# First router and the last batch's attention output reordered around the first expert loop

## The chip, the cores and the metric
One Trainium2 chip, all 8 cores, each working alone on 4 of the 32 batches with a copy of all weights. The metric is the device time of the slowest core in microseconds (us), the median of the runs. Engines in the profile: PE (TensorE matmul), PEld (its weight loads), DVE (VectorE), ACT (ScalarE), POOL (GpSimd), SP (SyncE, which only issues DMAs here).

## The reference
A residual stream `x` of 32 batches, 128 tokens of width 128, goes through four stages:

```python
x = x + tanh(g_xattn[0]) * L0_xattn(layernorm(x), ctx)      # 16 heads of 8, rotary angles, 77 context rows
x = x + tanh(g_ffn[0])   * L0_ffn(layernorm(x))             # spiking mixture of experts, below
x = x + tanh(g_xattn[1]) * L1_xattn(layernorm(x), ctx, ctx)  # one head of 128
x = x + tanh(g_ffn[1])   * L1_ffn(layernorm(x))             # 8 SwiGLU experts of 341, top 4, and a shared one

# L0_ffn: 8 experts, top 2
cont = sigmoid(inputs @ W_enc + b_enc) @ W_s2c + b_s2c       # 64 wide
probs = softmax(cont @ Wr + br); topk, renormalised -> gate
h = relu(einsum('tm,emh->eth', cont, W1) + b1)
y = einsum('eth,ehm->etm', h, W2) + b2
expert_out = einsum('etm,te->tm', y, gate)
decoded = sigmoid(expert_out @ W_c2s + b_c2s) @ W_dec + b_dec
return layernorm(decoded) * ln_g + ln_b
```

## The kernel before
Each core has four batches in two groups of two (group 0 is batches 0 and 1, group 1 is batches 2 and 3). The engines' instruction streams are written out by hand, one block for each engine, and run in the order in which they stand; semaphores (`wait_ge`) tie them. Nothing but that order decides when an operation runs once its inputs are there. `B` is 4, so `B - 1` is the last batch; `NB` is 2; `E0` is 8 experts.

The first attention runs over 16 units of four heads. A batch's output is closed by five steps: `output_sum`, `output_inverse`, `output_divide` on DVE (normalise the heads), `out_turn` on PE (transpose, L1379) with `turned` on ACT (copy, L690), `out_project` on PE (bias row L1386 and output weights L1387), and `residual0` on DVE (L974), which raises `x_done`. `front_norm(g)` then takes the mean and variance of group g (L110, L114), `pool_inverse` on POOL the inverse deviation (L125, L128), `front_rows(g)` on DVE the normalised rows (L133), and `front_turn(g)` on PE their transpose (L139).

The first feed-forward stage of group 0 runs over this: `front_input(0)` gives the 64 wide `cont`, kept by ACT in full as `c` (L717) and in its rounded high part `cs` (L722); `front_input_low` on DVE (L989) puts the low part beside it and raises `c_ready`. `front_logits` on PE (L1443) and on DVE (L218 to L230), `scalar_exp` on ACT (L238) and `vector_gates` on DVE (L253 to L289) make the gates, which the page calls `router_parts`. `front_gates` (PE, L295) turns them and `front_keep` (ACT, L300) keeps them as `gt`.

The expert loop, for each expert e: `hidden(e)` on PE (L1462, L1463: low and high part of the first weights into a bank), `relu(e)` on ACT (L732, tile `si`), `spread_gate0(e)` on PE (L1474, the expert's gate over all rows), `gated0(e)` on DVE (L1001, gate times relu, tile `gated`), `expert_out(e)` on PE (L1490, on the page a pair of matmuls). Two banks each hold the hidden values and the spread gates, three tiles the gated values. So `relu(n)` waits for `gated0(n - 2)`, `spread_gate0(n)` for `gated0(n - 2)`, and `hidden(n)` for `relu(n - 2)`. `expert_bias(0)` (PE, L1484, L1485) opens the sum and needs the third small weight piece. Behind the loop comes a serial tail: `tail_high` (ACT, L739), `tail_low` (DVE, L1006), `tail_spikes` (PE), `tail_tanh` (ACT), `tail_decode` (PE, L1515), the layer norm of the decoded rows on DVE and POOL (`d_norm`), `tail_add` (DVE, L1024), `a_norm_` and `a_rows` (DVE), and the second attention from `a_turn(0)` on.

Weights that PE multiplies in two parts come in pieces through a ring of eight buffers: ACT casts the high part (`piece_high_`, L694), POOL takes the low part (`piece_low_`, L600). Pieces 0 to 2 are the small ones (`small` is 3); the next eight are quarters of the last stage's weights `w1` and `w2`, which nothing reads before 73 us. POOL's stream around the change is: a memset of `l_sel` (L645), pieces 2 and 3, a DMA of `l_sel` (L651) behind `after_attention0` (all of the first attention done, `x_done` of the last batch among it), the inverse deviation for group 1, two bias additions `ffn_bias` (L607) that need `front_rows(1)`, pieces 4, 5 and 6, and then the inverse deviation of `d_norm`.

`keep_warm` issues matmuls on a zero tile (L1334) whose result nobody reads.

Of the kernel before, what the change touches and what calls it, by code (L numbers as in the profile page):

```python
# [10 lines left out]
B = BATCHES // CORES  # L11
# [305 lines left out]
def build(nc, x_d, ctxt_d, gates_d, wa_d, rows_d, const_d, ws_d, wf_d, wl_d, sel0_d, sel1_d, w1_d, w2_d, w3_d, out_d):  # L317
    with ExitStack() as ctx:
# [217 lines left out]
        def after_attention0(engine):  # L536

            engine.wait_ge(w_done.sem, B)
            engine.wait_ge(x_done.sem, B)
            engine.wait_ge(p2_ready.sem, UNITS)  # L540
            engine.wait_ge(ot_ready.sem, B)
# [6 lines left out]
        with nc.Block() as block:  # L548
# [41 lines left out]
            def _(pool):  # L590
# [7 lines left out]
                def piece_low_(i):  # L598
                    pool.wait_ge(piece_high.sem, i + 1)
                    nc.gpsimd.tensor_tensor(piece(low_of, i), came(i), piece(high_of, i).bitcast(F32), ALU.subtract)\  # L600
                        .then_inc(piece_low.sem, 1)
# [41 lines left out]
                f_norm.pool_inverse(nc, pool, 0, exponent)  # L643
                pool.wait_ge(pv_done.sem, UNITS)
                nc.gpsimd.memset(sel1[:, :].bitcast(F32), 0.0).then_inc(sel1_zeroed.sem, 1)  # L645
                pool.wait_ge(c_ready.sem, 1)
                piece_low_(2)
                piece_low_(small)
                after_attention0(pool)
                pool.wait_ge(sel1_zeroed.sem, 1)  # L650
                nc.gpsimd.dma_start(sel1[0:2 * (E1 + 1), :], sel1_d.bitcast(F32R)).then_inc(sel1_in.sem, 16)  # L651
# [1 line left out]
                pool.wait_ge(f_norm.rows.sem, f_norm.rows.upto(1))  # L653
                ffn_bias(0)
                ffn_bias(1)
                for i in range(small + 1, small + 4):
                    piece_low_(i)
                d_norm.pool_inverse(nc, pool, 0, exponent)
                pool.wait_ge(f_done.sem, f_done.upto(0))
# [18 lines left out]
            def _(act):  # L678
# [9 lines left out]
                def turned(b):  # L688
                    act.wait_ge(on_turned.sem, b + 1)
                    nc.scalar.copy(ot[:, b % 2, :], bank_w[:, 0:T]).then_inc(ot_ready.sem, 1)  # L690

                def piece_high_(i):
                    act.wait_ge(piece_in[i % RING].sem, 16 * (i // RING + 1))
                    nc.scalar.copy(piece(high_of, i), came(i)).then_inc(piece_high.sem, 1)  # L694
# [127 lines left out]
                for u in range(UNITS):  # L822
# [28 lines left out]

                act.wait_ge(k1_made.sem, 1)
                nc.scalar.activation(kt[:, :], bank_s[0][:, 0:AS], ACT.Identity, bias=lcol("bk")).then_inc(k1_ready.sem, 1)
                router0.scalar_exp(nc, act, 0)
                act.wait_ge(v1_made.sem, 1)
                nc.scalar.copy(v1[:, :], bank_s[1][0:S, :]).then_inc(v1_ready.sem, 1)
                turned(B - 1)
                nc.scalar.mul(gl.rearrange("p a d -> p (a d)"), wf[:, WF["ln_g"][0]:WF["ln_b"][1]], tg[:, 2:3])\
                    .then_inc(gl_ready.sem, 1)
                piece_high_(small)  # L860
                front_keep(0)
                for e in range(E0):
                    relu(e)
                    if e in (3, 5, 7):
                        piece_high_(small + (e - 1) // 2)
                tail_high(0)
                front_turned(1)
                tail_tanh(0)
# [54 lines left out]
            def _(dve):  # L923
# [30 lines left out]
                def output_sum(b):  # L954

                    dve.wait_ge(pv_done.sem, QUADS * (b + 1))
                    parts = bank_o[b % 2][:, 0:HEADS * VP].rearrange("t (h n c) -> t h c n", h=HEADS, n=3)
                    nc.vector.tensor_reduce(sums(), parts, AX.X, ALU.add).then_inc(o_sum.sem, 1)

                def output_inverse(b):  # L960
                    dve.wait_ge(o_sum.sem, b + 1)
                    nc.vector.reciprocal(rec[:, b % 2, :], sums()[:, :, HD]).then_inc(o_rec.sem, 1)
# [19 lines left out]
                def front_rows(g):  # L982
                    f_norm.vector_rows(nc, dve, g, f_xn[:, g, :, :])

                def front_input_low(g):
                    dve.wait_ge(c_full.sem, g + 1)
                    dve.wait_ge(c_high.sem, g + 1)
                    low = cs[M0:128, g, :]
                    nc.vector.tensor_tensor(low, c32[M0:128, :], low.bitcast(F32), ALU.subtract).then_inc(c_ready.sem, 1)  # L989
# [237 lines left out]
                output_inverse(B - 2)  # L1227
                output_divide(B - 2)
                residual0(B - 2)
                output_sum(B - 1)  # L1230
                output_inverse(B - 1)
                front_logits(0)
                output_divide(B - 1)
                router0.vector_gates(nc, dve, 0)
                front_input_low(0)
                residual0(B - 1)
                front_norm(1)
                for e in range(E0):
                    gated0(e)
                    if e == 4:  # L1240
                        front_rows(1)
                tail_low(0)
                dve.wait_ge(d_made.sem, 1)
                d_norm.vector_moments(nc, dve, 0)
# [85 lines left out]
            def _(pe):  # L1330
# [375 lines left out]
                keep_warm(bank_t[0], 1)  # L1706
                front_logits(0)
                values()
                out_turn(B - 1)
                keep_warm(bank_t[0], 2)  # L1710
                out_project(B - 1)
                keep_warm(bank_t[0], 2)
                front_gates(0)
                hidden(0)
                hidden(1)
                spread_gate0(0)
                spread_gate0(1)
                expert_bias(0)
                for e in range(2, E0):
                    hidden(e)  # L1720
                    spread_gate0(e)
                    expert_out(e - 2)
                for n in range(E0 - 2, E0):
                    expert_out(n)
                front_turn(1)
# [175 lines left out]
```

## Time and profile before

| | |
|---|---|
| median of 3 runs | 143.04 us (142.95 to 143.07) |
| the profiled execution | 142.92 us, its span 141.1 us |
| the cores' spans | 140.6 to 141.1 us, TensorE clock granted 1.0 on all |
| PE busy | 131.0 us, 93% of the span |
| DVE busy | 103.3 us, 73% |
| ACT busy | 71.8 us, 51% |
| POOL busy | 54.1 us, 38% |

The span is the time from the first to the last instruction of the slowest core; the device time of the same execution holds 1.8 us more, which lie around it. Busy times include the matmuls of `keep_warm`, and a busy PE may be one whose work nobody waits for, so the share of PE says little on where time is lost; the chain of waits and the engines' instructions in order of time do. A row of the order of time has the start, the duration, the engine, the line, the operation, its tiles, and in brackets how long the engine sat idle before it and whom it waited for.

### The profile page before, as it was taken

The page shows a single profiled execution, that of the slowest core. Times are in us where ns is not written, and L with a number is a line of the kernel's source. Part 1 is how long each engine was busy: PE and PEld are TensorE (multiplying, and loading weights), DVE is VectorE, ACT ScalarE, POOL GpSimd, SP SyncE. Part 2 cuts the span into 40 slices and gives each one's busy share as a digit, 9 for nine tenths or more (in the row PEclk, how much of TensorE's full clock was granted, in tenths as well). Part 3 has the DMA queues.
Part 4 walks back from the last instruction along what each step waited for, and adds up shares of the span by engine and source line. Part 5 has one row for each costly group of instructions (what it writes and reads, how often), then busy time and mean ns, then how long its engine had stood idle before and what let it go on. Part 6 is the DMA issues. An engine that isn't in the chain of part 4 may idle for free.

```text
span 141.1 us, 3065 instructions; the slowest of 8 cores (140.6 to 141.1 us)
## 1 busy us (share of the span) xinstructions
PE 131.0 (93%) x1013; PEld 112.5 (80%) x1013; DVE 103.3 (73%) x343; ACT 71.8 (51%) x169; POOL 54.1 (38%) x65
## 2 busy tenths in 40 slices
PE   6986999998898999898999999979999999999992
PEld 2464788887674887545798999979999999999992
DVE  0489999988649761594968798699869757766673
ACT  3053799897666695635854754333333333322330
POOL 8406688989261879722660166300200000000000
DMA  4759995123000198000000000000000010000001
GB/s 121 170 108 285 300 292 208 26 88 116 0 0 0 13 359 217 37 0 2 5 0 0 0 0 0 5 2 2 0 5 0 5 37 0 0 7 0 0 0 37
DMA packets 4929, 8.64 MB, mean 61 GB/s; under 512 B 655, under 2 KB 2704, under 8 KB 4896
## 3 DMA queue, kind: packets, MB, share of 16 engines
q1 hardware_dynamic: 4690, 8.10, 19.9%
q0 software_dynamic: 80, 0.29, 0.8%
q8 instruction: 8, 0.13, 0.4%
q14 instruction: 7, 0.06, 0.2%
q10 hardware_dynamic: 144, 0.07, 0.2%
HBM read 8.19 MB, written 0.26 MB: 60 GB/s over the span
## 4 chain that ended last, share of the span: by engine, by line
PE 65%; POOL 13%; issue 9%; DVE 7%; ACT 4%; DVEq 0%; POOLq 0%; ACTq 0%
PE bank L1635 14%; POOL a_p L595 9%; PE bank L305 8%; PE bank L306 8%; PE bank L307 8%; PE bank L1334 5%; PE bank L1490 4%; POOL l_sel L645 2%; PE bank L1345 2%; PE bank L1474 2%; POOL wsl L600 1%; PE bank L1614 1%; PE bank L1515 1%; PE bank L1462 1%; DVE x L1143 1%
## 5 line engine op out<-in xcount | busy, mean ns | idle before, releaser
L795 ACT ACTIVATE si<-bank 128x256 f32<-128x256 f32 x48 | 18.5, 385 | 32.3 <-PE bank L307 32.3
L1635 PE MATMUL bank<-l_w,gated 128*128 128x128 f32 x192 | 28.6, 274 | 0.0
L1116 DVE TENSOR_TENSOR gated<-bank,si 128x256 f32<-128x256 f32 x48 | 20.2, 420 | 7.2 <-ACT si L795 5.9
L1635 PEld LDWEIGHTS bank<-l_w,gated 128*128 128x128 f32 x192 | 25.1, 190 | 0.0
L305 PE MATMUL bank<-xh,w1l 128*128 128x256 f32 x48 | 17.9, 373 | 0.0
L595 POOL TENSOR_TENSOR a_p<-a_p 77x512 f16<-77x512 f32 x13 | 14.8, 1153 | 2.1 <-ACT a_p L686 1.8
L1334 PE MATMUL bank<-idle 128*128 128x512 bf16 x37 | 12.8, 461 | 1.2 <-DVE idle L1173 1.2
L306 PE MATMUL bank<-xl,w1h 128*128 128x256 f32 x48 | 13.6, 282 | 0.0
L307 PE MATMUL bank<-xh,w1h 128*128 128x256 f32 x48 | 13.5, 281 | 0.0
L307 PE MATMUL bank<-xh,w2h 128*128 128x256 f32 x48 | 13.4, 279 | 0.0
L305 PE MATMUL bank<-xh,w2l 128*128 128x256 f32 x48 | 13.4, 278 | 0.0
L306 PE MATMUL bank<-xl,w2h 128*128 128x256 f32 x48 | 13.4, 278 | 0.0
L1345 PE MATMUL bank<-a_kb,a_qz 128*128 128x308 f32 x32 | 11.7, 452 | 1.3 <-DVE a_qz L1164 1.1
L600 POOL TENSOR_TENSOR w1l<-ring,w1h 128x768 fp32r<-128x768 f32 x4 | 7.3, 1830 | 9.7 <-DVE router_parts L289 7.0
L683 ACT ACTIVATE a_p<-bank 77x512 f32<-77x512 f32 x16 | 9.5, 593 | 2.9 <-PE bank L1356 1.9
L1143 DVE SCALAR_TENSOR_TENSOR x<-bank,l_gx,x 128x128 f32<-128x128 f32 x32 | 9.6, 342 | 0.9 <-PE bank L1635 0.5
L1126 DVE TENSOR_TENSOR gated<-bank,gated 128x256 f32<-128x256 f32 x16 | 6.7, 420 | 4.6 <-PE bank L1614 4.5
L1356 PEld LDWEIGHTS bank<-const,a_ss 128*77 128x77 f32 x64 | 7.9, 146 | 2.7 <-DVE a_ss L943 0.4
L1356 PE MATMUL bank<-const,a_ss 128*77 128x128 f32 x64 | 9.6, 273 | 0.3 <-ACT a_p L686 0.3
L686 ACT ACTIVATE a_p<-bank 77x512 f16<-77x512 f32 x16 | 9.4, 586 | 0.0
L306 PEld LDWEIGHTS bank<-xl,w1h 128*128 128x128 f32 x48 | 9.2, 192 | 0.1
L1490 PE MATMUL bank<-gated,we 128*128 128x256 f32 x32 | 9.3, 384 | 0.0
(214 smaller groups left out, 315.1 us busy)
## 6 DMA issues: line engine op xcount, KB each, us to landing
ring<-in_w SPq DMA_DIRECT2D x8, 384.0 KB, 9.5
l_w<-in_w SPq DMA_DIRECT2D x4, 384.0 KB, 6.7
wf<-in_wf SPq DMA_DIRECT2D x1, 526.5 KB, 4.9
ring<-in_ws SPq DMA_DIRECT2D x2, 256.0 KB, 5.9
we<-in_ws SPq DMA_DIRECT2D x1, 512.0 KB, 7.1
a_wa<-in_wa SPq DMA_DIRECT2D x3, 128.0 KB, 4.1
wl<-in_wl SPq DMA_DIRECT2D x1, 265.0 KB, 6.3
x<-in_x SPq DMA_DIRECT2D x1, 256.0 KB, 3.1
```

The lines of the kernel that those rows point to most:

```text
L305: nc.tensor.matmul(out, w_low, m_high, start=start, stop=False)
L306: nc.tensor.matmul(out, w_high, m_low, start=False, stop=False)
L307: return nc.tensor.matmul(out, w_high, m_high, start=False, stop=stop)
L595: nc.gpsimd.tensor_tensor(p2[:, u % 4, :], p32[:, u % 2, :], p1[:, u % 4, :], ALU.subtract)\
L795: nc.scalar.activation(si[:, n % 2, :], bank_h1[n % 2][:, 0:GT], ACT.Silu).then_inc(si_ready.sem, 1)
L1116: nc.vector.tensor_tensor(out, bank_h2[n % 2][:, 0:GT], si[:, n % 2, :], ALU.mult)\
L1143: nc.vector.scalar_tensor_tensor(out=x[:, b, :], in0=sum_at(k, t), scalar=tg[:, 3:4] if e is None else gx[:, g, t, e:e + 1], in1=x[:, b, : ...
L1334: nc.tensor.matmul(bank[:, :], idle[:, 0:128], idle[:, :], start=True, stop=True)
L1345: nc.tensor.matmul(bank_s[u % 2][:, 0:NQ * S].rearrange("t (j s) -> t j s", j=NQ), qz[:, c, b * T:(b + 1) * T], kb[:, :, b, :], start=True ...
L1356: last = nc.tensor.transpose(bank_t[u % 2][0:S, j * T:(j + 1) * T], ss[:, u % 3, j, :], ident)
L1490: nc.tensor.matmul(bank_y[:, 0:GT], we2[:, e * 2 * M0:(e + 1) * 2 * M0], hp[:, n % 3, :], start=False, stop=e == E0 - 1).then_inc(y_made.s ...
L1635: made = nc.tensor.matmul(sum_at(k, t), ag[:, n % 4, t * T:(t + 1) * T], w3[:, c * 128:(c + 1) * 128], start=first and (final or t == 0), ...
```

## The change
Four streams are written in another order, and one wait is another.

- DVE: `front_input_low(0)` stands directly behind the residual of batch `B - 2`, then the logits and the gates of group 0. The output steps of the last batch, which stood before, between and behind these, go into the expert loop: the sum after expert 0, inverse and divide after expert 1, residual and `front_norm(1)` after expert 4. `front_rows(1)` goes from the middle of the loop to behind it.
- PE: `hidden(0)` and `hidden(1)` go ahead of the gates, `hidden(e + 2)` stands in the round of expert e, `out_turn(B - 1)` stands in round 3 and `out_project(B - 1)` in round 4. Four `keep_warm` matmuls around the output steps become six around the first hidden products.
- ACT: the cast of piece 3 goes ahead of the copy of the values, `relu(0)` and `relu(1)` ahead of keeping the gates; `turned(B - 1)` comes after `relu(4)`; the casts of pieces 4, 5 and 6 come after `relu(2)`, `relu(5)` and `relu(7)` (before: 3, 5 and 7).
- POOL: waits for the gates of group 0 in place of `c_ready` ahead of piece 2, and piece 4 goes ahead of the DMA of `l_sel`; two pieces and not three stand between `ffn_bias` and the inverse of `d_norm`.

```diff
@@ GpSimd
-                pool.wait_ge(c_ready.sem, 1)
+                pool.wait_ge(router0.steps.sem, router0.steps.upto(0))
                 piece_low_(2)
                 piece_low_(small)
+                piece_low_(small + 1)
                 after_attention0(pool)
...
                 ffn_bias(0)
                 ffn_bias(1)
-                for i in range(small + 1, small + 4):
+                for i in range(small + 2, small + 4):
                     piece_low_(i)
@@ ScalarE
-                router0.scalar_exp(nc, act, 0)
+                piece_high_(small)
                 act.wait_ge(v1_made.sem, 1)
                 nc.scalar.copy(v1[:, :], bank_s[1][0:S, :]).then_inc(v1_ready.sem, 1)
-                turned(B - 1)
+                router0.scalar_exp(nc, act, 0)
+                relu(0)
+                relu(1)
...
-                piece_high_(small)
                 front_keep(0)
-                for e in range(E0):
+                for e in range(2, E0):
                     relu(e)
-                    if e in (3, 5, 7):
-                        piece_high_(small + (e - 1) // 2)
+                    if e == 4:
+                        turned(B - 1)
+                    if e in (2, 5, 7):
+                        piece_high_(small + 1 + (2, 5, 7).index(e))
@@ VectorE
                 residual0(B - 2)
-                output_sum(B - 1)
-                output_inverse(B - 1)
+                front_input_low(0)
                 front_logits(0)
-                output_divide(B - 1)
                 router0.vector_gates(nc, dve, 0)
-                front_input_low(0)
-                residual0(B - 1)
-                front_norm(1)
                 for e in range(E0):
                     gated0(e)
+                    if e == 0:
+                        output_sum(B - 1)
+                    if e == 1:
+                        output_inverse(B - 1)
+                        output_divide(B - 1)
                     if e == 4:
-                        front_rows(1)
+                        residual0(B - 1)
+                        front_norm(1)
+                front_rows(1)
                 tail_low(0)
@@ TensorE
                 values()
-                out_turn(B - 1)
+                hidden(0)
                 keep_warm(bank_t[0], 2)
-                out_project(B - 1)
-                keep_warm(bank_t[0], 2)
+                hidden(1)
+                keep_warm(bank_t[0], 3)
                 front_gates(0)
-                hidden(0)
-                hidden(1)
+                keep_warm(bank_t[0], 1)
                 spread_gate0(0)
                 spread_gate0(1)
-                expert_bias(0)
+                hidden(2)
+                hidden(3)
                 for e in range(2, E0):
-                    hidden(e)
                     spread_gate0(e)
+                    if e == 2:
+                        expert_bias(0)
                     expert_out(e - 2)
+                    if e + 2 < E0:
+                        hidden(e + 2)
+                    if e == 3:
+                        out_turn(B - 1)
+                    if e == 4:
+                        out_project(B - 1)
```

DVE from the residual of batch `B - 2` on, before: sum and inverse of the last batch stand first (L958, L962), its divide (L968) lies inside the router, `cs`, the residual and the norm behind the gates.

```order
L974 SCALAR_TENSOR_TENSOR x<-bank,tg,x 128x128
L958 TENSOR_REDUCE bank<-bank 128x144
L962 RECIPROCAL a_rec<-bank 128x16
L218 TENSOR_TENSOR router_lg<-bank,wf 128x16
...
L289 TENSOR_TENSOR router_parts<-router_d,router_parts 128x2x8
L989 TENSOR_TENSOR cs<-c,cs 64x256
L974 SCALAR_TENSOR_TENSOR x<-bank,tg,x 128x128
L110 BN_STATS f_norm_stats<-x 128x6 x2
L114 BN_AGGR f_norm_mv<-f_norm_stats 128x2 x2
L1001 TENSOR_TENSOR gated<-bank,si 128x256 x5
L133 TENSOR_SCALAR f_xn<-x,f_norm_mv,f_norm_work 128x128 x2
L1001 TENSOR_TENSOR gated<-bank,si 128x256 x3
```

DVE from the end of the gates on, now (L1005 is the gated product, L962, L966 and L972 are the last batch's sum, inverse and divide, L978 its residual; `cs` now stands directly ahead of the logits, 14 rows ahead of `L289`):

```order
L289 TENSOR_TENSOR router_parts<-router_d,router_parts 128x2x8
L1005 TENSOR_TENSOR gated<-bank,si 128x256
L962 TENSOR_REDUCE bank<-bank 128x144
L1005 TENSOR_TENSOR gated<-bank,si 128x256
L966 RECIPROCAL a_rec<-bank 128x16
L972 TENSOR_TENSOR a_on<-bank,a_rec 128x128
L1005 TENSOR_TENSOR gated<-bank,si 128x256 x3
L978 SCALAR_TENSOR_TENSOR x<-bank,tg,x 128x128
L110 BN_STATS f_norm_stats<-x 128x6 x2
L114 BN_AGGR f_norm_mv<-f_norm_stats 128x2 x2
L1005 TENSOR_TENSOR gated<-bank,si 128x256 x3
L133 TENSOR_SCALAR f_xn<-x,f_norm_mv,f_norm_work 128x128 x2
```

The output steps of the last batch moved into the run of gated products, and the rows of group 1 (L133) behind the eighth gated product.

PE in rounds 3 and 4 of the expert loop now (L1480 spread gate, L1496 expert out, L1468 and L1469 hidden, L1385 the transpose of the last batch's output, L1392 and L1393 its projection):

```order
L1480 MATMUL bank<-gt,sel 128x256
L1496 MATMUL bank<-gated,we 128x256
L1468 MATMUL bank<-cs,wsl 128x256
L1469 MATMUL bank<-cs,wsh 128x256
L1385 MATMUL bank<-const,a_on 128x128
L1480 MATMUL bank<-gt,sel 128x256
L1496 MATMUL bank<-gated,we 128x256
L1468 MATMUL bank<-cs,wsl 128x256
L1469 MATMUL bank<-cs,wsh 128x256
L1392 MATMUL bank<-rows_in,one_row 128x128
L1393 MATMUL bank<-a_wa,a_ot 128x128
```

The transpose stands behind `hidden(5)` and the projection behind `hidden(6)`; both stood ahead of `front_gates(0)`.

POOL from the DMA of `l_sel` to the inverse of `d_norm`, before and then now:

```order
L651 DMA l_sel<-in_sel 18x3072
L125 TENSOR_SCALAR f_norm_work<-f_norm_mv 128x2
L128 TENSOR_TENSOR f_norm_work<-f_norm_work,exponent 128x2
L607 TENSOR_TENSOR x<-x,gl 128x256 x2
L600 TENSOR_TENSOR w2l<-ring,w2h 128x768
L600 TENSOR_TENSOR w1l<-ring,w1h 128x768
L600 TENSOR_TENSOR w2l<-ring,w2h 128x768
L125 TENSOR_SCALAR d_norm_work<-d_norm_mv 128x2
```

And now:

```order
L600 TENSOR_TENSOR w2l<-ring,w2h 128x768
L652 DMA l_sel<-in_sel 18x3072
L125 TENSOR_SCALAR f_norm_work<-f_norm_mv 128x2
L128 TENSOR_TENSOR f_norm_work<-f_norm_work,exponent 128x2
L607 TENSOR_TENSOR x<-x,gl 128x256 x2
L600 TENSOR_TENSOR w1l<-ring,w1h 128x768
L600 TENSOR_TENSOR w2l<-ring,w2h 128x768
L125 TENSOR_SCALAR d_norm_work<-d_norm_mv 128x2
```

One piece moved from behind the bias additions (L607) to ahead of the DMA; two remain between them and `d_norm`.

## Rows read from the trace of the kernel before

**Rows 1.** The chain of waits: start, us, engine, what it wrote, line

```profile
46.27 1.01 POOL wsl L600
...
52.21 1.56 PE bank L1490 x6
```

**Rows 2.** PE in order of time, 42 to 50 us

```profile
42.24 1.08 PE L1434 MATMUL bank<-wl,ctxt 128*77 128x128 f32 x8
...
44.51 0.49 PE L1386 MATMUL bank<-rows_in,one_row 128*128 128x128 f32 x2
44.84 0.39 PE L1387 MATMUL bank<-a_wa,a_ot 128*128 128x128 f32 x2
...
45.79 0.44 PE L295 MATMUL bank<-const,router_parts 128*128 128x128 f32 x2
...
46.82 0.43 PE L1474 MATMUL bank<-gt,sel 128*128 128x256 f32 x2
...
48.81 0.59 PE L1490 MATMUL bank<-gated,we 128*128 128x256 f32 x2
...
49.59 0.59 PE L1490 MATMUL bank<-gated,we 128*128 128x256 f32 x2
```

**Rows 3.** DVE in order of time, 41 to 60 us

```profile
41.96 0.61 DVE L958 TENSOR_REDUCE bank<-bank 128x144 f32<-128x432 f32 x1
...
42.77 0.11 DVE L218 TENSOR_TENSOR router_lg<-bank,wf 128x16 f32<-128x16 f32 x1
...
43.49 0.28 DVE L968 TENSOR_TENSOR a_on<-bank,a_rec 128x128 f32<-128x128 f32 x1
43.69 0.28 DVE L253 TENSOR_TENSOR router_eq<-router_eq,const 128x128 f32<-128x128 f32 x1
...
45.56 0.17 DVE L289 TENSOR_TENSOR router_parts<-router_d,router_parts 128x16 fp32r<-128x16 f32 x1
45.76 0.42 DVE L989 TENSOR_TENSOR cs<-c,cs 64x256 fp32r<-64x256 f32 x1
46.22 0.35 DVE L974 SCALAR_TENSOR_TENSOR x<-bank,tg,x 128x128 f32<-128x128 f32 x1
...
47.30 0.79 DVE L1001 TENSOR_TENSOR gated<-bank,si 128x256 f32<-128x256 f32 x2
...
50.84 0.59 DVE L133 TENSOR_SCALAR f_xn<-x,f_norm_mv,f_norm_work 128x128 f32<-128x128 f32 x2
...
52.06 0.94 DVE L1001 TENSOR_TENSOR gated<-bank,si 128x256 f32<-128x256 f32 x2 [0.30 <-ACT si L732]
...
57.74 0.25 DVE L114 BATCH_NORM_AGGREGATE d_norm_mv<-d_norm_stats 128x2 f32<-128x6 f32 x2
...
59.35 0.61 DVE L1024 SCALAR_TENSOR_TENSOR x<-dn,d_norm_work,x 128x128 f32<-128x128 f32 x2 [0.71 <-POOL d_norm_work L128]
```

**Rows 4.** ACT in order of time, 41 to 50 us

```profile
41.62 0.47 ACT L722 ACTIVATE cs<-bank,c_bias 128x256 fp32r<-128x256 f32 x1
...
46.27 0.37 ACT L300 CAST gt<-bank 128x256 fp32r<-128x256 f32 x1 [0.68 <-PE bank L295]
...
48.10 0.48 ACT L732 ACTIVATE si<-bank,wf 128x256 f32<-128x256 f32 x1 [0.48 <-DVE gated L1001]
...
49.26 0.82 ACT L694 CAST w2h<-ring 128x768 fp32r<-128x768 f32 x1
```

**Rows 5.** POOL in order of time, 40 to 59 us

```profile
40.17 2.66 POOL L645 MEMSET l_sel<- 128x3072 f32 x1 [3.89 <-PE bank L1370]
...
51.51 1.42 POOL L607 TENSOR_TENSOR x<-x,gl 128x256 f32<-128x256 f32 x2 [0.79 <-DVE f_xn L133]
52.89 1.81 POOL L600 TENSOR_TENSOR w2l<-ring,w2h 128x768 fp32r<-128x768 f32 x1
...
58.33 0.19 POOL L125 TENSOR_SCALAR d_norm_work<-d_norm_mv 128x2 f32<-128x2 f32 x1
```

**Rows 6.** Busy time by stretch: us, PE, PEld, DVE, ACT, POOL (instructions), TensorE clock, DMA share

```profile
74.00:110.00 36.00, 35.01 (x295) 34.24 (x294) 30.27 (x119) 15.23 (x41) 7.03 (x9) 1.00 0.01 1
```

## The prediction
> **What bounds the kernel now.** I read the chain of waits first, then each engine in order of time over 40 to 62 us. From 74 us on PE is the bound: in the 36 us from 74 it is busy 35.01 us [rows 6], with work that all counts. The changed stretch is 42 to 60 us, and the clock of TensorE is 1.0 over the whole span, its upper level. In it three things matter.
>
> First, the gates. DVE makes the router between 42.77 and 45.73 (45.56 + 0.17) with one foreign instruction, the last batch's divide, inside [rows 3]. PE turns the gates at 45.79, ACT keeps them at 46.27, and PE spreads them only at 46.82, because `hidden(0)` and `hidden(1)` stand in between [rows 2, 4].
>
> Second, the expert loop. The chain enters it at POOL's third small piece (46.27, for which `expert_bias` waits) and leaves it with the last expert products, 52.21 + 1.56 = 53.77 [rows 1]. Inside, a round takes 49.59 - 48.81 = 0.78 us of PE [rows 2]: PE is its bound, and DVE and ACT have slack.
>
> Third, the tail behind the loop is serial, and POOL is in it. The statistics of `d_norm` are there at 57.74 + 0.25 = 57.99, but POOL starts their inverse at 58.33, when its third large piece ends, and DVE's `tail_add` at 59.35 waits for POOL [rows 3, 5]. So POOL is already late by 0.3 us, and its queue, not the loop, sets that step. POOL's queue goes back to `ffn_bias` at 51.51, and this to `front_rows(1)`, done at 50.84 + 0.59 = 51.43 [rows 3, 5]. Everything of group 0 after `tail_add` is one chain of single steps (norm, turn, queries, scores, attend, norm, first products of the last stage), with DVE's work for group 1 queued behind it. A shift there goes through to 74 us and, PE being the bound from there, to the end.
>
> **The gates, earlier.** `c_high` is there at 41.62 + 0.47 = 42.09 [rows 4]. `front_input_low` starts at 42.13, right behind the residual, and the next instruction 0.46 later, as after it before (45.76 to 46.22) [rows 3]: logits at 42.59, not 42.77. The router took 2.96 us from there to its last part; without the divide, whose slot was 43.69 - 43.49 = 0.20 [rows 3], 2.76: done at 45.35. Turn on PE 0.06 later and 0.44 long, keep on ACT 0.04 and 0.37 [rows 2, 4]: 46.26, and the gates are spread at 46.31. That is 0.51 us ahead of 46.82. Its cover: `hidden(0)` needs `cs` (42.55) and the end of the value products (42.24 + 1.08 = 43.32) [rows 2]; `hidden(1)` needs the copy of the values, about 43.9; both and the six idle matmuls end before 45.4. The exponential comes at about 44.1, and is needed at about 44.3. The third small piece now starts at 45.4, not 46.27, and ends (1.01 us [rows 1]) ahead of `expert_bias`. Moving the cast of piece 3 (0.82 [rows 4]) ahead of the values' copy costs nothing, as ACT waited for these until 43.3. The removed idle matmuls cost nothing and give nothing.
>
> **The loop, with the output steps.** Prices: gated product 0.42 with its start 0.04 behind what it waits for, or 0.34 behind its forerunner where it waits for nothing (two take 0.79 less 0.42 [rows 3]); relu 0.48, cast 0.82 [rows 4]; on PE 0.43 for `expert_out`, 0.24 for `hidden`, 0.12 for a spread gate, which make up the round of 0.78. I walked the four queues.
> - PE: spread gates and `hidden(2)`, `hidden(3)` to 47.13; round 2 with the bias 1.03, to 48.16; round 3 0.79 and the transpose 0.16, with `hidden(5)` held some 0.07 by `relu(3)`, which stands behind a cast: to 49.18; round 4 0.79, to 49.97. Only now comes the projection, which ends 44.84 + 0.39 - 44.51 = 0.72 us after its start [rows 2]: 50.69.
> - DVE: `gated0(0)` 46.65 to 47.07, the sum 0.61, `gated0(1)` done 48.03, inverse and divide (0.26, my estimate from the neighbours, and 0.28) done 48.53, `gated0(2)` done 48.87, `gated0(4)` done about 50.1. Then DVE reaches `residual0(3)`, and **waits some 0.6 us for the projection**. Behind this wait stand `front_norm(1)` and `gated0(5)`. From the residual's start to the next gated product it is 47.30 - 46.22 = 1.08 us [rows 3]: 50.73 + 1.08 = 51.81, and `gated0(5)` is done at 52.23.
> - `relu(7)` and `spread_gate0(7)` wait for it: relu done 52.75, `gated0(7)` done 53.21; before it was 52.06 + 0.94 = 53.00 [rows 3]. PE makes three expert products from 52.5, 0.43 each, and ends at 53.8. Before: 53.77.
> So the lead of 0.51 us and the two hidden products made early are spent inside the loop: 0.45 of PE work (transpose and projection) that used to lie in idle time, and about 0.4 of PE waiting for DVE. Sum at the loop's end: 0.0.
>
> **POOL behind it.** `front_rows(1)` now starts behind `gated0(7)`: 53.13, and 0.59 long [rows 3], done at 53.73 where it was 51.43. `ffn_bias` starts at 53.81 for 51.51. From it to the inverse of `d_norm` were 1.38 us of biases and three pieces in 58.33 - 52.89 = 5.44, 1.81 each; now two: 1.38 + 3.63 = 5.01 [rows 5]. The inverse starts at 53.81 + 5.01 = 58.82, **0.49 us later** than 58.33. Moving one piece ahead gives back 1.81, the late rows take 2.30. The statistics wait ready since 58.0. The piece, the DMA of `l_sel` and the inverse for group 1 ahead of all this are no limit: 50.2, and 1.8 after the residual, 52.5. The DMAs of the last stage's weights, which wait for `x_done`, go out about 4.5 us later and are wanted only at 80 us: nothing.
>
> Sum: loop 0.0, POOL +0.49. The profiled execution took 142.92, 0.12 below the median; against the median 143.04 + 0.5 = **143.5 us**. Bounds: the projection may end 0.1 earlier when PE comes to it without a pause (+0.4). If nothing stalls DVE, `gated0(7)` ends at about 52.5 and the inverse starts at 58.1: -0.2. If DVE waits 0.4 more (projection or `turned` held by ACT, where this stands behind `relu(4)`), +0.9.
>
> **A rule against it.** DVE's `front_input_low` reads two SBUF tiles and now runs at 42.13, under POOL's memset, 40.17 to 42.83; it ran before at 45.76 with POOL idle [rows 3, 5]. No row here has an instruction of this kind under a memset. The Trainium skill (Advanced Engine Details and Errata, DVE Details) says POOL shares a read and a write interface with DVE and conflicts with DVE instructions that have two SBUF inputs. By that rule it might be held until the memset ends.
>
> **Rivals.**
> - *Nothing measurable*: `gated0(7)` ends between 52.4 and 53.0, POOL's lateness stays within 0.3 of today's. For it: PE's walk has 0.1 to 0.2 of play at each of six steps, and `expert_out` in the page's 0.78 is already the bound. Time 142.8 to 143.3.
> - *Faster*: the lead of 0.51 goes through the loop, DVE does not wait since the projection is there, and POOL's queue ends with it. It needs `gated0(7)` done by 52.3, that is 0.9 ahead of my walk. 143.04 - 0.5 = 142.5. Against it: the projection cannot end before 49.97 + 0.6, whatever DVE does, and DVE comes to it at 50.1.
> - *The stall grows* (slower, the same side): the exponential or `relu(3)` comes later behind ACT's casts, and each 0.1 at the loop's start is 0.1 at POOL; +0.9, 143.9.
> - *The memset holds `front_input_low`*: 42.83 in place of 42.13, 0.70 later for gates, loop, rows and POOL: 0.49 + 0.70 = +1.2, 144.2.
> - *The change does not do what it says* (gates no earlier, exponential late): the lead is 0 and the loop ends 0.5 later; that is within the two rivals before.
>
> **How the numbers follow.** 0.2% is 0.29 us, about what can be told from no change. Forecast (DVE stalls at the residual, POOL late by 0.1 to 0.8): 0.45, time 143.5. Nothing measurable 0.20, faster 0.13, a larger stall 0.15, the memset 0.07. The forecast's low end (a sixth of it, 0.07) is within 0.2%: same 0.20 + 0.07 = 0.27; slower 0.38 + 0.15 + 0.07 = 0.60; faster 0.13. The range for 8 in 10 cuts most of the faster case and most of the memset's: 142.8 to 144.1.
>
> **What would show it.** In the profile after: spread gates at 46.3 (wrong if later than 46.6); `front_input_low` 0.42 long at 42.13 (the memset's rival if longer or later); DVE idle about 0.6 us ahead of the residual, released by PE's projection, at 50.7; `gated0(5)` from 51.8; the last expert product ending at 53.8; `ffn_bias` at 53.8; the inverse of `d_norm` starting directly behind POOL's last piece at 58.8, and `tail_add` waiting for it at 59.8, for 59.35. Wrong would be: `tail_add` waiting for its own statistics, or no DVE idle time before the residual.

## The result and the profile after

The changed kernel takes 144.08 us (median of 4, 143.87 to 144.26) against 143.05 of the kernel before: 1.0076 times, 95% interval 1.006 to 1.0092, so 1.03 us slower. The forecast was 143.5, slower by 0.5; the direction was right and the size half of what came, and the median lies only 0.02 below the upper bound of 144.1. In some executions of these kernels, whatever the kernel, cores are granted a lower clock and the time lies more than 1.5% above the same kernel's best; ratios and times here and below leave those executions out.

The chain of waits of the changed kernel, from the projection to `tail_add` (start, us, engine, what it wrote, line), beside [rows 1]:

```profile
span 142.3 us, 3069 instructions; the slowest of 8 cores (141.6 to 142.3 us)
```

```profile
50.69 0.22 PE bank L1392 x2
50.91 0.24 PE bank L1393 x2
51.17 0.36 DVE x L978
51.56 0.50 issue
52.07 0.63 POOL l_sel L652
52.78 0.18 POOL f_norm_work L125
53.05 0.73 POOL f_norm_work L128
53.80 0.61 DVE f_xn L133 x2
54.48 1.41 POOL x L607 x2
55.89 1.77 POOL w1l L600
57.66 1.77 POOL w2l L600
59.52 0.20 POOL d_norm_work L125
59.79 0.71 POOL d_norm_work L128
60.53 0.62 DVE x L1028 x2
```

The chain no longer runs through the expert products and the decode. It goes from the projection to the residual, and from there through the whole of POOL's queue to `tail_add`. DVE over the same time, beside [rows 3]:

```profile
41.82 0.35 DVE L978 SCALAR_TENSOR_TENSOR x<-bank,tg,x 128x128 f32<-128x128 f32 x1 [1.73 <-PE bank L1393]
42.31 0.42 DVE L993 TENSOR_TENSOR cs<-c,cs 64x256 fp32r<-64x256 f32 x1
...
45.46 0.18 DVE L289 TENSOR_TENSOR router_parts<-router_d,router_parts 128x16 fp32r<-128x16 f32 x1
47.15 0.42 DVE L1005 TENSOR_TENSOR gated<-bank,si 128x256 f32<-128x256 f32 x1 [1.51 <-PE bank L1480]
...
51.17 0.35 DVE L978 SCALAR_TENSOR_TENSOR x<-bank,tg,x 128x128 f32<-128x128 f32 x1 [0.63 <-PE bank L1393]
...
53.21 0.42 DVE L1005 TENSOR_TENSOR gated<-bank,si 128x256 f32<-128x256 f32 x1 [0.27 <-ACT si L733]
53.80 0.60 DVE L133 TENSOR_SCALAR f_xn<-x,f_norm_mv,f_norm_work 128x128 f32<-128x128 f32 x2 [0.16 <-POOL f_norm_work L128]
...
58.38 0.25 DVE L114 BATCH_NORM_AGGREGATE d_norm_mv<-d_norm_stats 128x2 f32<-128x6 f32 x2
...
60.53 0.61 DVE L1028 SCALAR_TENSOR_TENSOR x<-dn,d_norm_work,x 128x128 f32<-128x128 f32 x2 [1.25 <-POOL d_norm_work L128]
```

`tail_add` waits 1.25 us for POOL, where it waited 0.71 [rows 3]; with POOL on time the wait is 0.46 (the run with the pieces elsewhere, below). The statistics of `d_norm` are ready at 58.63, POOL takes them up at 59.52. PE, beside [rows 2], spreads the gates at 46.68 (46.82 before), projects at 50.52, and ends the last expert product at 52.89 + 1.50 = 54.39 (53.77 before, [rows 1]):

```profile
46.68 0.47 PE L1480 MATMUL bank<-gt,sel 128*128 128x256 f32 x2 [0.34 <-ACT gt L300]
...
50.52 0.39 PE L1392 MATMUL bank<-rows_in,one_row 128*128 128x128 f32 x2
...
52.89 1.50 PE L1496 MATMUL bank<-gated,we 128*128 128x256 f32 x6
```

This execution enters the stretch 0.13 us later than the one before: the residual of batch `B - 2` starts at 41.82, and in the kernel before at 41.69.

```profile
41.69 0.35 DVE L974 SCALAR_TENSOR_TENSOR x<-bank,tg,x 128x128 f32<-128x128 f32 x1 [1.73 <-PE bank L1387]
```

Set against that, the inverse of `d_norm` starts 59.52 - 58.33 - 0.13 = 1.06 us later. On PE the lateness arrives by way of DVE: the first hidden product of group 1 (L1468) waits for `cs`, which DVE makes behind `tail_add`, and behind it stands the turn of the second attention's rows (L139), at 63.80 for 62.61 before, again 1.06 later. PE now with the turn from the chain of waits, then PE before:

```profile
62.39 0.39 PE L1468 MATMUL bank<-cs,wsl 128*128 128x256 f32 x1 [0.49 <-DVE cs L993]
```

```profile
63.80 0.50 PE bank L139 x2
```

```profile
62.61 0.49 PE L139 MATMUL bank<-const,l_a_xn 128*128 128x128 f32 x2
```

This is the whole loss: 36 us of the last stage, moved by 1.2 us, hold the same work as [rows 6]:

```profile
75.20:111.20 36.00, 35.00 (x294) 34.24 (x293) 30.26 (x119) 15.17 (x41) 7.03 (x9) 1.00 0.01 1
```

### The profile page after: what moved, and what is told of

Read it like the earlier page. It is cut to its first block, busy times and chain, and to the rows that moved or that the text cites. A ratio compares the mean times of both kernels' runs of the same rounds, so it can differ in the third digit from the quotient of the medians.

```text
span 142.3 us, 3069 instructions; the slowest of 8 cores (141.6 to 142.3 us)
## 1 busy us (share of the span) xinstructions
PE 131.6 (92%) x1015; PEld 112.2 (79%) x1015; DVE 103.4 (73%) x343; ACT 71.8 (50%) x169; POOL 54.2 (38%) x65
## 4 chain that ended last, share of the span: by engine, by line
PE 63%; POOL 15%; DVE 11%; issue 5%; ACT 4%; DVEq 0%; POOLq 0%; ACTq 0%
PE bank L1641 14%; POOL a_p L595 9%; PE bank L305 8%; PE bank L306 8%; PE bank L307 8%; PE bank L1340 5%; PE bank L1496 3%; PE bank L1480 2%; PE bank L1351 2%; PE bank L139 1%; PE bank L1620 1%; POOL w1l L600 1%; POOL w2l L600 1%; PE bank L1468 1%; DVE x L1147 1%
## 5 line engine op out<-in xcount | busy, mean ns | idle before, releaser
L1340 PE MATMUL bank<-idle 128*128 128x512 bf16 x39 | 13.4, 457 | 1.2 <-DVE idle L1177 1.2
L733 ACT ACTIVATE si<-bank,wf 128x256 f32<-128x256 f32 x16 | 7.5, 473 | 3.7 <-PE bank L1469 2.1
```

The source lines that it names most:

```text
L1340: nc.tensor.matmul(bank[:, :], idle[:, 0:128], idle[:, :], start=True, stop=True)
```

## The experiments

Theory A: POOL's queue, from the residual through the DMA, the inverse for group 1, the rows, the biases and two pieces to `d_norm`, sets the tail. Theory B: the end of the expert loop sets it, with its stall on DVE. All kernels are the changed one unless the kernel before is named, and all are compared with the kernel before on the same chip, whose median was 143.0 to 143.3.

**One piece more in the queue.**

```diff
                 piece_low_(small)
-                piece_low_(small + 1)
...
-                for i in range(small + 2, small + 4):
+                for i in range(small + 1, small + 4):
```

> The changed kernel with piece 4 put back behind the biases on POOL, as in the kernel before; all else as changed. Theory (from ffn_bias on, POOL's queue alone sets the inverse of d_norm): one piece more, 1.78 to 1.81 us, goes through whole, 145.9 us. Rival (the queue is only just late, other work is late beside it): less than 1.2 us more, under 145.3.

146.84 us, ratio 1.0259 (1.024 to 1.0279), 3.6 to 3.7 above the kernel before and not 2.8. The profile splits it. This execution enters the stretch 0.17 us earlier than the changed kernel's (41.65 for 41.82), and POOL, in order of time, reaches `d_norm` at 61.13, which is 61.13 + 0.17 - 59.52 = 1.78 later, as A says:

```profile
61.13 0.19 POOL L125 TENSOR_SCALAR d_norm_work<-d_norm_mv 128x2 f32<-128x2 f32 x1
```

On core 0, whose clock is 1.0 throughout, the span is 143.9 us, for 142.0 before the piece was put back (median of the cores): 1.9 us, of which 0.24 is the difference between the two chips by the kernel before. On core 7 it is 145.0, and there the clock of TensorE falls behind a wait of 2.27 us for DVE, where the changed kernel waits 0.49. PE of core 7 in order of time:

```profile
64.00 0.39 PE L1467 MATMUL bank<-cs,wsl 128*128 128x256 f32 x1 [2.27 <-DVE cs L992]
```

The busy time of 62 to 66 us by engine (PE, PEld, DVE, ACT, POOL), then the mean clock, the DMA share and GB/s, on core 7:

```profile
62.00:66.00 4.00, 2.00 (x7) 1.19 (x8) 3.62 (x16) 0.22 (x1) 1.15 (x3) 0.80 0.00 0
```

The same stretch on core 0, which waits the same 2.27 us:

```profile
62.00:66.00 4.00, 2.08 (x10) 1.04 (x10) 3.67 (x17) 0.28 (x2) 1.07 (x3) 1.00 0.00 0
```

So a late POOL can cost more than its lateness, 1.1 us more on the slowest core here.

**The inverse for group 1 ahead of the DMA.**

```diff
+                f_norm.pool_inverse(nc, pool, 1, exponent)
                 after_attention0(pool)
                 pool.wait_ge(sel1_zeroed.sem, 1)
                 nc.gpsimd.dma_start(sel1[0:2 * (E1 + 1), :], ...)
-                f_norm.pool_inverse(nc, pool, 1, exponent)
```

> The changed kernel with the inverse of f_norm for group 1 ahead of the DMA of l_sel on POOL. In the changed kernel the DMA starts 0.55 us behind the residual it waits for, takes 0.63, and front_rows(1) waits 0.16 for the inverse behind it. Theory: the inverse is ready by 53.3, the rows start at 53.55 behind the last gated product and not at 53.80, POOL's whole queue moves by 0.25: 143.8 us. Rival (the DMA's issue is not what delays the inverse): the same 144.1.

143.80 us, ratio 1.0051 (1.0038 to 1.0064): 0.7 above the kernel before in place of 1.03. The inverse starts as soon as the statistics are there, and the rows follow the last gated product without a wait. POOL, then DVE, in order of time:

```profile
52.14 0.19 POOL L125 TENSOR_SCALAR f_norm_work<-f_norm_mv 128x2 f32<-128x2 f32 x1 [1.59 <-DVE f_norm_mv L114]
```

```profile
53.00 0.42 DVE L1005 TENSOR_TENSOR gated<-bank,si 128x256 f32<-128x256 f32 x1 [0.27 <-ACT si L733]
53.34 0.59 DVE L133 TENSOR_SCALAR f_xn<-x,f_norm_mv,f_norm_work 128x128 f32<-128x128 f32 x2
```

The DMA in front of the inverse was a link of the chain, worth the 0.25 us that A expected.

**The gap in front of that DMA.** It starts 0.55 us behind the residual's end.

```diff
-                after_attention0(pool)
                 pool.wait_ge(sel1_zeroed.sem, 1)
+                pool.wait_ge(p2_ready.sem, UNITS)
+                pool.wait_ge(ot_ready.sem, B)
+                pool.wait_ge(w_done.sem, B)
+                pool.wait_ge(x_done.sem, B)
```

> The changed kernel with the five waits ahead of POOL's DMA of l_sel in another order: the residual of the last batch, which comes last, is now waited for last. In the changed kernel the DMA starts 0.55 us behind the end of that residual. Theory (three further waits stand behind it, each taking its time on POOL's sequencer although long fulfilled): the gap falls to 0.3 or less, the inverse comes 0.25 or more earlier and rows and queue with it, 143.8 us. Rival (the gap belongs to the start of a DMA on an idle POOL, or to the statistics on DVE beside it): it stays at 0.55 and the time at 144.1.

144.1 us, ratio 1.0068 (1.0053 to 1.0083): no change. The residual ends at 51.20 (DVE), the DMA starts at 51.79 (POOL), in order of time:

```profile
50.85 0.35 DVE L981 SCALAR_TENSOR_TENSOR x<-bank,tg,x 128x128 f32<-128x128 f32 x1 [0.63 <-PE bank L1396]
```

```profile
51.79 0.63 POOL L655 DMA_DIRECT2D l_sel<-in_sel  x1 [1.34 <-DVE x L981]
```

The order of the waits is not the cause. Where the DMA stands behind other work and waits for nothing it follows at once (at 49.02 in the kernel before, behind a piece). What fills the 0.55 us on an idle POOL stays open. DVE's statistics (L110) run beside it and end 0.02 us ahead of the DMA's start in the changed kernel and 0.06 in this one; no run moved the one without the other, so that rival of the expectation is not ruled out.

**The stall inside the loop, twice.** First the residual and `front_norm(1)` behind the sixth gated product:

```diff
-                    if e == 4:
+                    if e == 5:
                         residual0(B - 1)
                         front_norm(1)
```

> The changed kernel with the last batch's residual and front_norm behind the sixth gated product, not the fifth, so that this product does not wait behind DVE's stall for the projection. Theory (POOL's queue sets the tail): the loop's end moves from 54.39 to about 53.8, but front_rows(1) still waits for POOL's inverse until 53.8, so the inverse of d_norm stays at 59.5 and the time at 144.0 to 144.1. Rival (the stall inside the loop is the loss): 143.5.

144.56 and 144.71 us, the two executions of six that are left to compare, 1.6 above the kernel before, so both theories missed the time. The stall had only moved (DVE in order of time):

```profile
51.22 0.42 DVE L1005 TENSOR_TENSOR gated<-bank,si 128x256 f32<-128x256 f32 x1 [0.81 <-PE bank L1480]
51.56 0.34 DVE L978 SCALAR_TENSOR_TENSOR x<-bank,tg,x 128x128 f32<-128x128 f32 x1
...
54.18 0.60 DVE L133 TENSOR_SCALAR f_xn<-x,f_norm_mv,f_norm_work 128x128 f32<-128x128 f32 x2 [0.86 <-POOL f_norm_work L128]
```

`spread_gate0(5)` stands behind the projection on PE, which I had overlooked: DVE now waits 0.81 us for that gate where it waited 0.63 for the projection. This execution enters the stretch 0.13 earlier than the changed kernel's, so the residual at 51.56 comes 51.56 + 0.13 - 51.17 = 0.52 later and the rows 0.51 later, and the time is 0.55 longer. That fits A's chain, which starts at the residual; the forecast had not counted the residual as later. So the spread gate was put ahead of the projection too:

```diff
-                    spread_gate0(e)
+                    if e != 5:
+                        spread_gate0(e)
...
                     if e == 4:
+                        spread_gate0(5)
                         out_project(B - 1)
```

> The changed kernel with the residual and front_norm behind gated0(5), as in the earlier run of that name, and now also spread_gate0(5) ahead of the projection on PE, so that gated0(5) no longer waits for the projection in any way. Theory (POOL's queue from the residual on sets the tail): the last expert product ends at about 53.7 and not 54.39, but the residual ends 0.16 later, so the inverse for group 1, the rows and the inverse of d_norm are 0.16 later too: 144.2 us, or 1.2 above the kernel before. Rival (the end of the loop sets the tail): 143.4 us, 0.4 above.

144.26 us, ratio 1.0092 (1.0079 to 1.0106). The last expert product now ends at 52.36 + 1.49 = 53.85, half a microsecond earlier than in the changed kernel, and the time is not better: A said 144.2, B 143.4 (PE, then DVE, in order of time):

```profile
52.36 1.49 PE L1496 MATMUL bank<-gated,we 128*128 128x256 f32 x6
```

```profile
53.86 0.60 DVE L133 TENSOR_SCALAR f_xn<-x,f_norm_mv,f_norm_work 128x128 f32<-128x128 f32 x2 [0.81 <-POOL f_norm_work L128]
...
60.60 0.61 DVE L1028 SCALAR_TENSOR_TENSOR x<-dn,d_norm_work,x 128x128 f32<-128x128 f32 x2 [1.40 <-POOL d_norm_work L128]
```

B falls: with POOL as late as it is, the end of the loop does not set the time. With the inverse ahead of the DMA as well:

> The same with the inverse of f_norm for group 1 ahead of the DMA on POOL. Theory: the rows start at 53.45 in place of 53.96, and all behind them moves by 0.5: 143.7 us, or 0.65 above the kernel before. Rival: as in the run beside it, since the end of the loop is the same: no difference between the two.

143.81 us, ratio 1.0055 (1.0041 to 1.0068), 0.45 better than its neighbour although the loop is the same. The turn of `f_xn` on PE waits for the rows too, and stands ahead of the decode, so the statistics of `d_norm` also came 0.42 earlier; but they still lay ready 1.0 us before POOL took them up (57.97 for 59.01), so POOL's queue set the time here too.

**The pieces elsewhere.** If POOL's queue is the loss, its pieces should go to where nobody waits.

```diff
                 ffn_bias(1)
-                for i in range(small + 2, small + 4):
-                    piece_low_(i)
...
                 a_norm.pool_inverse(nc, pool, 0, exponent)
+                piece_low_(small + 2)
                 pool.wait_ge(router0.steps.sem, router0.steps.upto(1))
                 attention_bias(0)
+                piece_low_(small + 3)
```

> The changed kernel with POOL's pieces 5 and 6 moved from behind ffn_bias to behind the a_norm inverse and behind attention_bias. Theory (POOL's queue sets the tail): the inverse of d_norm starts as soon as its statistics are there, 58.7 us in place of 59.52, and all behind it moves by 0.8: 143.3 us. Rival (the late loop end alone sets the tail, POOL only seems to): tail_add moves by less than 0.2 and the time stays at 143.9 to 144.1.

Ratio 1.0207 (1.0174 to 1.0239). One execution, the profiled one, had the full clock on all cores and took 144.64 us; in the other five one to three cores had a mean clock of 0.976 or 0.988, and they took 146.08 to 146.45. `tail_add` did start 0.8 us earlier, but the gain was lost at once (DVE, then POOL, in order of time):

```profile
59.70 0.61 DVE L1028 SCALAR_TENSOR_TENSOR x<-dn,d_norm_work,x 128x128 f32<-128x128 f32 x2 [0.46 <-POOL d_norm_work L128]
...
62.47 1.97 DVE L133 TENSOR_SCALAR l_a_xn<-x,a_norm_mv,a_norm_work 128x128 f32<-128x128 f32 x2
```

```profile
62.30 1.81 POOL L600 TENSOR_TENSOR w1l<-ring,w1h 128x768 fp32r<-128x768 f32 x1
```

The two instructions of `a_rows`, 0.60 us elsewhere, take 1.97 and end 0.33 behind POOL's piece, about the time that one of them needs. The rows were held until POOL was done. The same edit on the kernel before:

> The kernel before with the same move of pieces 5 and 6, nothing else. Theory: in the kernel before POOL was late by 0.28 us (58.33 for statistics ready at 57.99 and a start 0.06 behind), so 142.8 us. Rival (a piece under DVE's second router or under the second attention slows these by as much as it gives): 143.0 or more.

143.94 us in the profile with the full clock, 145.27 to 145.92 in five executions with one or two cores at 0.976 or 0.988, ratio 1.0153 (1.012 to 1.0186), and the same 1.97 us. With piece 5 made to wait until the rows are done:

```diff
                 a_norm.pool_inverse(nc, pool, 0, exponent)
+                pool.wait_ge(a_norm.rows.sem, a_norm.rows.upto(0))
                 piece_low_(small + 2)
```

> The changed kernel with pieces 5 and 6 behind the d_norm inverse as in the run before, but piece 5 now waits until a_rows(0) are done on DVE. There the two tensor_scalar instructions of a_rows took 1.97 us, for 0.60, and ended as POOL's piece did. Theory (POOL's queue sets the tail, and a POOL instruction over two SBUF tiles blocks DVE's tensor_scalar from SBUF to SBUF, and only such): a_rows 0.60, the router's two-input instructions behind it unchanged at 0.28, time 143.3 us. Rival (a DVE instruction with two SBUF inputs is blocked too): the first of the router behind a_rows lasts or ends 1.5 us later, 144.6 us or more.

144.23 us, ratio 1.0074 (1.0061 to 1.0086); nothing gained in time, and not the 144.6 of the rival. Up to the turn of the second attention's rows the lateness is gone. PE in order of time, 0.8 us earlier than the 63.80 of the changed kernel:

```profile
62.98 0.49 PE L139 MATMUL bank<-const,l_a_xn 128*128 128x128 f32 x2
```

So with POOL on time 0.8 of the 1.06 us are gone at that turn, and 0.26 are left, with the loop ending 0.5 later than in the kernel before. Behind it the router's second instruction after the rows is held (DVE, then POOL):

```profile
63.01 0.28 DVE L253 TENSOR_TENSOR router_eq<-router_eq,const 128x128 f32<-128x128 f32 x1
63.33 1.79 DVE L256 TENSOR_TENSOR router_gr<-router_gr,router_eq 128x128 f32<-128x128 f32 x1
```

```profile
63.17 1.80 POOL L600 TENSOR_TENSOR w1l<-ring,w1h 128x768 fp32r<-128x768 f32 x1 [0.82 <-DVE l_a_xn L133]
```

It reads two SBUF tiles, takes 1.79 us for 0.29, and ends some 0.15 behind the piece. L253 had started before the piece and was not held. On the kernel before:

> The kernel before with the same move, piece 5 behind a_rows(0), piece 6 behind attention_bias(0). Theory: POOL's lateness of 0.28 us in the kernel before goes, 142.8 us. Rival (two-input instructions are blocked too): 144.4 us or more.

143.77 us, ratio 1.0036 (1.0024 to 1.0049), with L256 at 1.80 us: half a microsecond above the kernel before, between theory and rival. The turn on PE came 0.25 earlier here (62.59 for 62.61, in an execution that enters the stretch 0.23 later), so POOL's lateness in the kernel before was worth that much up to there. My theory of POOL's lateness stood, my place for the pieces did not: in both places that I tried, DVE ran instructions that POOL held.

**Versions that put the output steps where the engines stand idle.** DVE has 1.51 us of nothing between the gates and the first gated product.

```diff
                 router0.vector_gates(nc, dve, 0)
+                output_sum(B - 1)
+                output_inverse(B - 1)
+                output_divide(B - 1)
...
-                    if e == 4:
+                    if e == 2:
                         residual0(B - 1)
                         front_norm(1)
-                front_rows(1)
+                    if e == 5:
+                        front_rows(1)
@@ TensorE
                 spread_gate0(1)
+                out_turn(B - 1)
                 hidden(2)
                 hidden(3)
+                out_project(B - 1)
```

ACT's `turned(B - 1)` goes ahead of `relu(2)`, and POOL's inverse ahead of the DMA.

> The changed kernel with the output steps of the last batch taken out of the loop's rounds and put where the engines stood idle: sum, inverse and divide on DVE between the gates and the first gated product (1.51 us idle there), transpose and projection on PE around hidden(2) and hidden(3), residual and front_norm behind gated0(2), rows behind gated0(5), the inverse for group 1 on POOL ahead of the DMA. Theory (the stall and the late rows were the loss, not the earlier router): the loop ends at about 53.8, POOL's biases start at 52.6, the inverse of d_norm starts right behind its statistics at 58.0, 142.8 us. Rival (moving anything into this loop costs what it gives): 143.5 us or more.

143.05 us where the kernel before takes 143.29 on this chip: ratio 0.9984 (0.9975 to 0.9993), so 0.2 better and clear of the rival's 143.5. The steps fit into the gap, and POOL now waits for the statistics and not they for it (DVE, then POOL):

```profile
45.80 0.61 DVE L961 TENSOR_REDUCE bank<-bank 128x144 f32<-128x432 f32 x1
...
47.39 0.76 DVE L1004 TENSOR_TENSOR gated<-bank,si 128x256 f32<-128x256 f32 x2 [0.36 <-PE bank L1478]
```

```profile
58.57 0.19 POOL L125 TENSOR_SCALAR d_norm_work<-d_norm_mv 128x2 f32<-128x2 f32 x1 [0.80 <-DVE d_norm_mv L114]
```

By the expectation PE is then the loop's bound, so two more hidden products went ahead of the gates (the projection into round 2, the residual behind `gated0(3)`, the rows behind `gated0(6)`):

```diff
-                keep_warm(bank_t[0], 3)
+                keep_warm(bank_t[0], 1)
+                hidden(2)
+                hidden(3)
                 front_gates(0)
...
                 spread_gate0(1)
                 out_turn(B - 1)
-                hidden(2)
-                hidden(3)
-                out_project(B - 1)
+                expert_bias(0)
```

> The kernel with the output steps in the gap, and further: hidden(2) and hidden(3) ahead of the turn of the gates in place of two idle matmuls, expert_bias ahead of the loop, the projection in round 2, residual and front_norm behind gated0(3), rows behind gated0(6). Theory (with the output steps out of DVE's way PE bounds the loop, and POOL is no longer late): 0.48 us of PE work leaves the loop and goes through, 142.6 us, or 0.5 below the median of the kernel before. Rival (PE's or DVE's waits, or POOL's third piece, take it back): no better than 0.2 below.

142.65 us against 143.08: ratio 0.9965 (0.9955 to 0.9976), better than both kernels. The last expert product ends at 53.65, and nothing waits for POOL's pieces (PE, then POOL):

```profile
51.91 1.74 PE L1494 MATMUL bank<-gated,we 128*128 128x256 f32 x6
```

```profile
57.97 0.19 POOL L125 TENSOR_SCALAR d_norm_work<-d_norm_mv 128x2 f32<-128x2 f32 x1 [0.37 <-DVE d_norm_mv L114]
```

## Why the prediction was wrong in size

The mechanism was the one forecast but for one link: POOL was late at `d_norm` because the rows of group 1 were late, but the rows waited for POOL's inverse and not, as forecast, for the last gated product. Each step against its number, with the 0.13 us by which this execution lies later taken off.

- *Gates 0.51 earlier*: 46.68 - 0.13 for 46.82, only 0.27 earlier. The logits came 0.05 later than said, the router took 2.87 us from there and not 2.76, and PE, standing idle, took the gates up 0.15 behind `gt` and not 0.05. Of the router's 0.11, 0.06 is its first instruction (0.17 long and not 0.11) and 0.04 the divide's slot, which gave back 0.16 of its 0.20. The first gated product came 0.47 behind the spread gate and not 0.34.
- *`front_input_low` under the memset*: 0.42 us at 42.31, not held. The rival with 0.70 is out.
- *DVE stalls 0.6 for the projection*: 0.63, at 51.17 - 0.13 = 51.04 where 50.73 was said. Right but for the 0.31 by which the loop began and ran later.
- *`gated0(7)` done at 53.21*: 53.50. Off by 0.29, the same 0.3.
- *The inverse for group 1 is no limit, 1.8 us after the residual, 52.5*: **the step that failed**. From the residual's start it was ready after 0.35 + 0.55 + 0.63 + 0.08 + 0.98 = 2.59 us, at 53.76, behind the last gated product (53.63). The prediction shows no working for its 1.8, which holds the 1.70 that the DMA and the inverse take in the kernel before (49.02 to 50.72) and 0.1 more; the wait of 0.55 ahead of the DMA is not in it, nor most of the residual's own 0.35. So this chain was dropped from the sum. It made the rows 0.25 later, which the run with the inverse ahead of the DMA gave back.
- *POOL's queue from the biases on, 5.01*: 54.48 to 59.52 is 5.04. Right.
- *Loop end no earlier, the sum in POOL*: the loop end came 0.5 later than before (54.39 - 0.13 - 53.77), so its term of 0.0 was wrong; it did not matter, as the run without the stall shows.

The sum, 0.49, thus lacked 0.3 for gates and loop and 0.25 for the inverse: 0.49 + 0.3 + 0.25 = 1.04, measured 1.06 in the trace and 1.03 in time. The bounds that I gave were those of single steps; two misses on the same side together reached the upper one.

The time lies between two rivals of the prediction, the larger stall (143.9) and the memset (144.2), and neither is what happened: the stall was 0.63 and `cs` was not held. The rival "nothing measurable" counted on play in PE's steps; from the spread gates to the end of the loop PE took 7.71 us (46.68 to 54.39) for the 7.5 said. The sentence that POOL was late in the kernel before by 0.3 us holds in the trace, but no run turned that alone into time: the two that tried paid more on DVE. The kernel with the steps in the gap, where POOL is on time, is 0.2 better than the kernel before.

## What to carry to other kernels

When steps are moved into a loop, follow the whole chain that starts at the moved step's result, through every queue it enters, with the start of each DMA in it; here the residual opened a chain of 9 us to `tail_add`, most of it on POOL, while the loop looked like the place of the loss. Look for the idle time that a change opens: the moved steps fitted into the 1.51 us that the earlier gates had left on DVE. And before a queue's work is moved into another engine's time, check which instructions of the other engine it would hold.

## What the runs showed of the hardware

POOL held instructions of DVE over SBUF. Two tensor_scalar on DVE from SBUF to SBUF, and in another run a tensor_tensor on DVE with two SBUF inputs, started during a POOL tensor_tensor of 1.8 us and ended only behind it (1.97 us for 0.60, 1.79 for 0.29). It seems to work the other way round too: in the changed kernel POOL's first instruction of the `a_norm` inverse starts at 62.04 under DVE's `cs` (61.91 to 62.33, two SBUF inputs) and takes 0.34 us, where the same step of `d_norm` takes 0.19. DVE instructions that read one input from PSUM ran beside POOL's pieces at their usual length (the gated product at 47.15, 0.42 us, under a piece from 46.67 to 48.50). The Trainium skill (Advanced Engine Details and Errata, GPSIMD Details; the prediction names DVE Details, the section behind it) says that POOL shares a read and a write interface with DVE and conflicts with DVE instructions in a two-port mode or with two SBUF inputs. For two SBUF inputs these traces agree; whether the tensor_scalar ran in such a mode no trace shows. Under a memset of POOL an instruction with two SBUF inputs was not held (0.42 us at 42.31, memset from 40.29 to 42.95), so for this memset the measurement decides against the rule as I had applied it.

The DMA that POOL issued behind a wait started 0.54 to 0.59 us after the end of what it waited for, in both orders of the waits that were run, and at once where POOL came to it from other work. POOL's inverse behind a wait started 0.09 us after its statistics (52.05 to 52.14, in the run with the inverse first).

With one piece more on POOL, the granted clock of TensorE fell to its lower level, 1.2 GHz, after PE had stood idle for 2.27 us on core 7 (0.50 over 64.5 to 66.5 us, a mean of 0.80 over 62 to 66), and stayed at 1.0 on core 0, which had idled as long. The span of core 7 is 1.1 us longer. With an idle time of 0.49 us at this place, in the changed kernel, the clock stays at 1.0 (cores 0, 6 and 7, 62 to 70 us).
